# Result tiles with a 512-column matmul for act_h, and a spare size of 320 columns

### What does this kernel compute?

```python
xe = jnp.zeros((E, cap + 1, D), x.dtype).at[experts, pos_safe].set(xf[tokens])[:, :cap]
h = jax.nn.silu(jnp.einsum('ecd,edf->ecf', xe, W1)) * jnp.einsum('ecd,edf->ecf', xe, W3)
ye = jnp.einsum('ecf,efd->ecd', h, W2)                     # F = 1024, D = 256
yp = ye[experts, jnp.minimum(pos_safe, cap - 1)]
wk = weights * kept.astype(weights.dtype)
out = jnp.zeros((T, D), x.dtype).at[tokens].add(wk[:, None] * yp)
```

### Which lines change?

In `results` the two matmuls that have act_h as their stationary operand become one: its moving operand is the high and the low half of w2 side by side (512 columns), and its output is a whole PSUM bank. The matmul of act_l adds to the second half of that bank. ScalarE copies the second half to ys, and VectorE then adds the first half to it; the store and the reuse of the bank wait for that add. In the last expert the second part of VectorE's `weigh_low` comes after its adds for LAST, and in every expert `low_rows(e, LAST)` comes between the adds of FIRST. The SPARE chunk gets a further size, 320 columns, for counts over 1152 and up to 1216; its last result tile has 64 slots.

```diff
--- before.py
+++ after.py
@@ -83,7 +83,7 @@
     CHUNKS = [(0, 384), (896, CAP - 896), (384, 512)]
     NC = len(CHUNKS)
     FIRST, SPARE, LAST = range(NC)
-    SIZES = [0, 256, 384]
+    SIZES = [0, 256, 320, 384]
     YT = CAP // P
     STORES = 2 * NC
     ZR = 4
@@ -94,13 +94,16 @@
     NSTAGE = 3
     assert (KD, J, B, E, F, CAP) == (2, 8, 4, 8, PW, 1280) and 0 < NQB <= TAIL
 
+    def tiles(n):
+        return -(-n // P)
+
     def places(c):
         return sum(n for _, n in CHUNKS[:c]) // P
 
     def stores_of(c, n):
 
         pair = 1 if c == SPARE and n == 2 * P else 2
-        return [list(range(t, min(t + pair, n // P))) for t in range(0, n // P, pair)]
+        return [list(range(t, min(t + pair, tiles(n)))) for t in range(0, tiles(n), pair)]
 
     def by_count(eng, count, body):
 
@@ -280,7 +283,7 @@
         p_g = [ps[:, 2 * i, :] for i in range(2)]
         p_u = [ps[:, 2 * i + 1, :] for i in range(2)]
         p_xt = [ps[:, 4 + k, :] for k in range(KD)]
-        p_y = [ps[:, 6 + i, 0:D] for i in range(2)]
+        p_y = [ps[:, 6 + i, :] for i in range(2)]
 
 
         x_in = [sem(f"x_in{b}") for b in range(B)]
@@ -358,6 +361,7 @@
         ah_ready = sem("ah_ready")
         al_ready = sem("al_ready")
         y_done = sem("y_done")
+        y_low_ready = sem("y_low_ready")
         ys_ready = sem("ys_ready")
         stored = [sem(f"stored{i}") for i in range(2)]
         due_ready = sem("due_ready")
@@ -759,13 +763,15 @@
                             before(t)
                             place = YT * e + places(c) + t
 
-                            more_places = CHUNKS[c][1] // P - t if t == n // P - 1 else 1
+                            more_places = CHUNKS[c][1] // P - t if t == tiles(n) - 1 else 1
                             act.wait_ge(y_done, place + 1)
-                            act.activation(ys[u][:, t - together[0], :], p_y[t % 2], ACT.Copy)\
-                               .then_inc(ys_ready, more_places)
+                            m = min(P, n - t * P)
+                            act.activation(ys[u][0:m, t - together[0], :], p_y[t % 2][0:m, D:2 * D], ACT.Copy)\
+                               .then_inc(y_low_ready, more_places)
                         act.wait_ge(ys_ready, place + more_places)
-                        dst = slots[bass.ds(e * CAP + CHUNKS[c][0] + together[0] * P, len(together) * P), :]
-                        act.dma_start(dst.rearrange("(t p) d -> p t d", p=P), ys[u][:, 0:len(together), :])\
+                        m = min(P, n - together[0] * P)
+                        dst = slots[bass.ds(e * CAP + CHUNKS[c][0] + together[0] * P, len(together) * m), :]
+                        act.dma_start(dst.rearrange("(t p) d -> p t d", p=m), ys[u][0:m, 0:len(together), :])\
                            .then_inc(stored[u], 16)
 
                 def spare(n):
@@ -773,8 +779,8 @@
                         hidden(SPARE, n)
                         results(SPARE, n)
                         return
-                    act.wait_ge(ys_ready, YT * e + places(SPARE))
-                    act.sem_inc(ys_ready, CHUNKS[SPARE][1] // P)
+                    act.wait_ge(y_low_ready, YT * e + places(SPARE))
+                    act.sem_inc(y_low_ready, CHUNKS[SPARE][1] // P)
                     act.sem_inc(sg_ready, KF)
                     act.sem_inc(ah_ready, KF)
                     for u in range(2):
@@ -973,7 +979,8 @@
                 def results(c, n, before=lambda t: None):
                     if c == FIRST:
                         pe.wait_ge(w2_in, 16 * (e + 1))
-                    for t in range(n // P):
+                    for t in range(tiles(n)):
+                        m = min(P, n - t * P)
                         before(t)
                         if t >= 2:
                             pe.wait_ge(ys_ready, YT * e + places(c) + t - 1)
@@ -981,11 +988,13 @@
                             if t == 0:
                                 pe.wait_ge(ah_ready, STEPS * e + KF * c + f + 1)
                                 pe.wait_ge(al_ready, STEPS * e + KF * c + f + 1)
-                            ts = slice(t * P, (t + 1) * P)
-                            mm = three(p_y[t % 2], (act_h[:, f, ts], act_l[:, f, ts]),
-                                       (w2_use[:, f, 0, :], w2_use[:, f, 1, :]), f == 0, f == KF - 1)
-
-                        mm.then_inc(y_done, CHUNKS[c][1] // P - t if t == n // P - 1 else 1)
+                            ts = slice(t * P, t * P + m)
+                            pe.matmul(p_y[t % 2][0:m, :], act_h[:, f, ts], w2_use[:, f, :, :].rearrange("p h d -> p (h d)"),
+                                      start=(f == 0), stop=False)
+                            mm = pe.matmul(p_y[t % 2][0:m, D:2 * D], act_l[:, f, ts], w2_use[:, f, 0, :],
+                                           start=False, stop=(f == KF - 1))
+
+                        mm.then_inc(y_done, CHUNKS[c][1] // P - t if t == tiles(n) - 1 else 1)
 
                 def turn_last(t):
                     if t == 2:
@@ -1328,10 +1337,23 @@
                             low_hidden(c, f - 1, n)
                     low_hidden(c, KF - 1, n)
 
+                def results(c, n, before=lambda t: None):
+                    for u, together in enumerate(stores_of(c, n)):
+                        for t in together:
+                            before(t)
+                            dve.wait_ge(y_low_ready, YT * e + places(c) + t + 1)
+                            m = min(P, n - t * P)
+                            y = ys[u][0:m, t - together[0], :]
+                            dve.tensor_tensor(y, p_y[t % 2][0:m, 0:D], y, ALU.add)\
+                               .then_inc(ys_ready, CHUNKS[c][1] // P - t if t == tiles(n) - 1 else 1)
+
                 def spare(n):
                     if n:
                         hidden(SPARE, n)
+                        results(SPARE, n)
                         return
+                    dve.wait_ge(ys_ready, YT * e + places(SPARE))
+                    dve.sem_inc(ys_ready, CHUNKS[SPARE][1] // P)
                     dve.wait_ge(al_ready, STEPS * e + KF * SPARE)
                     dve.sem_inc(al_ready, KF)
                     dve.sem_inc(hm_ready, KF)
@@ -1344,13 +1366,14 @@
 
                 hidden(FIRST, CHUNKS[FIRST][1])
                 low_rows(e, SPARE)
-                low_rows(e, LAST)
+                results(FIRST, CHUNKS[FIRST][1], lambda t: low_rows(e, LAST) if t == 2 else None)
                 dve.wait_ge(counts_ready, 1)
                 count = dve.value_load(counts[0:1, bass.ds(e, 1)], min_val=0, max_val=TOP_K * T)
                 by_count(dve, count, spare)
                 weigh_low(range(B // 2))
                 hidden(LAST, CHUNKS[LAST][1])
                 low_rows(e + 1, FIRST)
+                results(LAST, CHUNKS[LAST][1])
                 weigh_low(range(B // 2, B))
```

### What does the profiler show before the change?

One profiled execution on the slowest core, in us unless ns is written; L12 is line 12 of the kernel. 1 busy time (PEld: TensorE's weight loads), 2 busy tenths in 40 slices (PEclk: granted clock), 3 DMA queues, 4 the chain that ended last, 5 costly groups with the idle time before them and its releaser, 6 DMA issues. The chain is left out here.

```text
span 813.7 us, 12307 instructions
## 1 busy us (share of the span) xinstructions
PE 704.0 (87%) x4282; PEld 642.6 (79%) x4285; DVE 373.5 (46%) x805; ACT 277.0 (34%) x588; POOL 314.5 (39%) x252
## 2 busy tenths in 40 slices
PE   2897996636999999999999999999999999998900
PEld 1456886636989998998999989889998998997800
DVE  7869775521342642363353242542533263246732
ACT  3635562321333332333343343242333333343300
POOL 5515177766300720045036000900910063057874
PEclk9599996677999999999999999999999999999955
DMA  7970022326145513365463156455504455454365
GB/s 255 419 286 1 15 104 99 121 89 212 63 180 165 193 44 122 136 222 201 151 219 116 46 199 206 142 210 188 176 0 168 155 189 210 148 156 121 97 219 168
DMA packets 55954, 126.30 MB, mean 155 GB/s; under 512 B 6419, under 2 KB 34457, under 8 KB 54396
## 3 DMA queue, kind: packets, MB, share of 16 engines
q1 hardware_dynamic: 40572, 100.64, 34.6%
q0 software_dynamic: 6144, 16.62, 6.6%
q10 hardware_dynamic: 9216, 8.78, 3.2%
HBM read 50.30 MB, written 31.85 MB: 101 GB/s over the span
## 5 line engine op out<-in xcount | busy, mean ns | idle before, releaser
L1325 DVE TENSOR_TENSOR hm<-sg,ps 128x384 f32<-128x384 f32 (+2 forms) x160 | 96.1, 601 | 311.5 <-ACT sg L750 310.3
L543 POOL CAST w_next<-stage 128x1024 fp32r<-128x1024 f32 x42 | 48.2, 1147 | 345.5 <-DMA stage<-in_L_ffn_W_dram 345.5
L750 ACT ACTIVATE sg<-ps 128x384 f32<-128x384 f32 (+2 forms) x160 | 84.7, 529 | 242.6 <-PE ps L958 242.6
L956 PE MATMUL ps<-w_use,act_h 128*128 128x256 f32 x536 | 155.4, 290 | 6.2 <-DVE act_l L1316 6.2
L957 PE MATMUL ps<-w_use,act_h 128*128 128x256 f32 x536 | 152.3, 284 | 0.0
L958 PE MATMUL ps<-w_use,act_l 128*128 128x256 f32 x536 | 152.2, 284 | 0.0
L956 PE MATMUL ps<-xl_short,w_use 128*128 128x384 f32 (+1 forms) x384 | 128.4, 334 | 3.4 <-DVE xl_short L1273 2.4
L958 PE MATMUL ps<-xh_short,w_use 128*128 128x384 f32 (+1 forms) x384 | 127.9, 333 | 2.5 <-issue 2.5
L957 PE MATMUL ps<-xh_short,w_use 128*128 128x384 f32 (+1 forms) x384 | 127.9, 333 | 0.0
L1316 DVE TENSOR_TENSOR act_l<-hm,act_h 128x384 fp32r<-128x384 f32 (+2 forms) x160 | 122.4, 768 | 1.6
L956 PEld LDWEIGHTS ps<-w_use,act_h 128*128 128x128 f32 x536 | 103.4, 193 | 8.5 <-issue 8.2
(11 more groups left out here) (199 smaller groups left out, 873.6 us busy)
## 6 DMA issues: line engine op xcount, KB each, us to landing
w_use<-w_next SPq DMA_DIRECT2D x56, 512.0 KB, 2.9
stage<-in_L_ffn_W_dram SPq DMA_DIRECT2D x48, 512.0 KB, 8.7
w_use<-w_next SPq DMA_DIRECT2D x7, 2048.0 KB, 9.2
expert_slots<-zeros SPq DMA_DIRECT2D x1, 10240.0 KB, 40.8
expert_slots<-ys ACTq DMA_DIRECT2D x27, 256.0 KB, 11.1
rows_short<-expert_slots SPq DMA_DIRECT2D x17, 384.0 KB, 4.2
xs<-in_x_dram SPq DMA_DIRECT2D x4, 1024.0 KB, 11.4
rows_long<-expert_slots SPq DMA_DIRECT2D x8, 512.0 KB, 4.8
```

The lines of the kernel that those rows point to most:

```text
L543: pool.tensor_copy(hi, src).then_inc(w_hi, 1)
L750: act.activation(sg[f % 2][:, 0:n], p_g[f % 2][:, 0:n], ACT.Silu).then_inc(sg_ready, 1)
L956: pe.matmul(o, ah, bl, start=first, stop=False)
L1325: dve.tensor_tensor(hm[f % 2][:, 0:n], sg[f % 2][:, 0:n], p_u[f % 2][:, 0:n], ALU.mult)\
```

### How fast was the old version?

| what | value |
|---|---|
| median of 3 runs | 818.16 us (812.19 to 820.17) |
| profiled execution | 815.51 us, span 813.7 us |
| TensorE (PE) busy | 704.0 us, 87% of the span |
| VectorE (DVE) busy | 373.5 us, 46% |
| ScalarE (ACT) busy | 277.0 us, 34% |
| GpSimd (POOL) busy | 314.5 us, 39% |
| mean granted TensorE clock | 0.929 of full speed |
| gathers of result rows, POOL L592 | x64, 66.2 us busy, mean 1034 ns |

### What happened to the run time?

New time over old: 0.9951, so close to no change.

The changed kernel took 812.06 us (median of 19 runs, 808.68 to 816.23) against 816.03 us before (19 runs); the ratio is 0.9951, 95% interval 0.9936 to 0.9967. The profiled execution of the changed kernel took 816.23 us (span 814.3 us), the longest of its 19. It left expert 0's last result tile 3.9 us later than the profiled one of before (260.92 against 257.04 us). That comes from ahead of any changed instruction: expert 0 waited for the same rows until 192.01 us in place of 187.63 us. So the two are compared by stretches and not by their ends.

What follows compares the result with a forecast made beforehand. TensorE was taken to bound the expert loop, and a chain of 64 GpSimd gathers the end. 818.2 - 6.4 (wide matmul) - 1.3 (320 columns) + 1.2 (added costs) gave about 811.7; predicted 812 us, range 805.5 to 817.5.

Steps and rivals of the forecast that it cites:

- the smaller spare size: SPARE chunk in the expert loop: 320 columns in place of 384 saves 2.6 us a chunk; half a chunk taken, 1.3 us.
- 1.2 us had been allowed for all that the change adds: Costs entered as +1.2 us: the releasing store issued about 0.8 us later, and some tenths for one more branch.
- The wide matmul saves 0.107 us for each result tile: Result tiles: eight pairs at 0.347 us replace three matmuls at 0.360 us; 60 tiles before the gathers' release give 6.4 us.
- VectorE's add hides, with a store 0.8 us later: After each eviction: an add of 0.45 us mostly hides, as TensorE has a 2.8 us tile before needing that bank.
- the feared 0.5 us for each of 27 tiles: Slower case: busy VectorE frees result banks late, 27 waiting tiles lose 0.5 us each, about 825 us; over 1% slower: 0.04.
- The weighing that moves behind the adds lies beside the gathers and costs nothing: Expert 7: weighing moved behind the adds runs beside the gathers, which stay the limit; no separate cost was entered.

### Why the time was right and two of its steps were not

The forecast was 812 us, and 812.06 us was measured. That it is met so closely is luck. The forecast gain was 6.5 us and the measured one is 4.0 us; and the forecast started from 818.2 us, the median of three runs, where 19 runs of the kernel before have their median at 816.03 us, 2.1 us lower. Inside the gain, two terms were wrong with opposite sign: the loop gained 3.8 us more by the smaller spare size than was forecast, and behind the loop 7.3 us were lost, where 1.2 us had been allowed for all that the change adds.

- **The wide matmul saves 0.107 us for each result tile.** Right, on average. Each wide and narrow pair of matmuls starts 0.345 us after the last, where three narrow ones took 0.36 us. Between the last tile of expert 0 and the first chunk of 320 columns, 20 tiles brought 2.14 us (evictions at 257.04 and 435.84 us before, at 260.92 and 437.58 us after), which is 0.107 us each.
- **The smaller spare size was entered as half a chunk, 1.3 us.** Too small by 3.8 us. Two chunks run at 320 columns (64 matmuls of that shape at each of the three places, 32 for a chunk), and each went from 19.65 to 17.10 us: 5.1 us. The price of a chunk was right at 2.6 us; how many there are could not be read from the profile before. From the last tile of expert 0 to the last FIRST tile of expert 7 the loop gained 10.7 us, where the forecast's terms make 7.1 us (54 tiles at 0.107 us, and 1.3 us).
- **VectorE's add hides, with a store 0.8 us later.** Nearly right. An add takes 0.424 us, and from 230 to 790 us TensorE did not wait for a bank, so the feared 0.5 us for each of 27 tiles did not come. The store is issued 1.0 us after ScalarE's copy begins, 0.45 us later than before.
- **The weighing that moves behind the adds lies beside the gathers and costs nothing.** Wrong, and this is where most of the gain went. In the last expert VectorE weighs gathered rows for the output, in two lots of 16 instructions, while GpSimd issues further gathers. Before the change the second lot began beside the last result tiles, at 763.6 us, and ran on into the rows gathered after it, 20 instructions without a gap (8.0 us). Behind the adds it begins at 768.6 us, when more of those rows have come, and goes on for 28 instructions (11.2 us). In such a run the gathers come to a stop: some 5 us into it, from 774 to 779 us, the DMA engines moved 2 GB/s, and 308 GB/s after its end, and one gather took 7.62 us where the longest before took 4.05 us.

The main cause of the small outcome is therefore VectorE's weighing in long runs without a gap: the 64 gathers, which set the end, took 91.7 us from first to last in place of 84.4 us, and so 7.3 of the loop's 10.7 us were given back. The 3.4 us that remain are near the measured 4.0 us. Runs on the chip showed it from both sides. Delaying the second lot alone in the kernel before, so that its run grew to 28 instructions, cost 3 us (818.31 against 815.33 us, TensorE's work untouched). Putting the second lot between the adds in the changed kernel brought the time to 806.21 us, a ratio of 0.989 in place of 0.995. Spreading the first lot over the hidden blocks as well brought it to 803.19 us (0.9855), with 82.2 us from first to last gather.

About half of the 7.3 us, 3.6 us, is the longer run of weighing. The rest is the first lot, which shows the same effect a second time: 16 instructions without a gap (730.6 to 737.1 us) held one gather for 2.46 us. Before the change they came as 12 and 4 with a gap of 1.0 us between, and no gather beside them took over 1.28 us. The same run held TensorE for 2.94 us (before, 1.78 us), and behind that wait the granted clock lay between its two levels, 1.2 and 2.4 GHz: 0.74 of full speed from 736 to 739 us and 0.69 from 739 to 742 us, where it had stayed at 1.00 before. LAST took 2.6 us longer by that (from the last FIRST tile to its first tile 30.65 us, before 28.08 us, and 26.56 us with the first lot spread), its first store landed later, and a gather waited 2.2 us where the program waits for it. That this wait is for the store is read from the program; the trace names no releaser.

The two parts of the change are also not the sum of their single effects. The wide matmul alone measured 815.15 against 815.33 us: its gain is about as large as what the weighing takes back. The size of 320 columns alone, with three matmuls for each step, was slower (826.14 against 818.41 us): its program was fetched again inside the loop, 29 code transfers against 10, and TensorE stood still for 3.42 us around one of them. With 320 in place of 256, so that the program has one variant of the spare chunk's code less, it was 815.01 against 815.74 us and 11 transfers. In the change the wide matmul shortens each variant, there are 11 transfers, and both chunks keep their 2.55 us.

### What carries over to other kernels?

When a tail is set by gathers that GpSimd issues, look at what runs on VectorE beside them: here the length of its runs without a gap counted, and moving work "off the critical path" into one run can put it back on. Spread such work between instructions that wait anyway. A further variant of a loop body chosen at run time has a price in code, which shows in the count of instruction transfers and not in the work it saves.
